# First stage of a recurrent layer with routed feed-forward: the output gate's product with the state computed on GpSimd, one chunk behind the scan

## The chip, the cores and the metric

One Trainium2 chip, all eight cores. Each core runs the same program on its own two sequences of 2048 tokens (4096 rows of 1024 channels); there is no exchange between cores. The metric is device time in microseconds of the slowest core.

## The reference

For rows x of [16, 2048, 1024], cut to what matters:

```python
xn = layernorm(x)
# recurrent part; r = rmsnorm(xn) * norm_w
f = maximum(sigmoid(r @ w_forget.T), 0.9); v = r @ w_input.T
o = sigmoid(r @ w_output.T)
h_t = f_t * h_{t-1} + (1 - f_t) * v_t      # per head of 128: key by value channel
s = xn + o_t * h_t.sum(over value channels)
# feed-forward on the same xn: router argmax picks one of 4 experts
z = gelu(xn @ W1[expert] + b1[expert]) @ Wo + bo + xn
out = x + s * silu(layernorm(z))
```

Since the state is only used summed over the value channels, the kernel carries that sum: with V the sum of a head's values at a step, S = f*S + (1-f)*V for each channel, and y = o*S.

## The kernel before

**Stages.** The first stage (to about 410 us) is the recurrent part and the routing: 8 tiles of 512 tokens (t), each with 8 chunks of 128 channels (one head), so 64 chunks n = 8t + c. The second stage (to 1035 us) is the first feed-forward product over 14 slots of up to 374 tokens of one expert, with the activations gathered by expert and transposed at its start. The last stage is the second product, layer norm and output, 32 units of 128 tokens.

**One chunk of the first stage**, by engine. TensorE (`proj`, L594) computes forget and output gate pre-activations, 8 matmuls of 512 columns each, and `heads` (L603) the head's value sum V, one matmul, into one of two banks `vb`. ScalarE (`gate`, L822) takes the sigmoid into `f_sb[n % 4]` and `o_sb[n % 4]`, [128, 512] f32. GpSimd (`fmax`, L392) clamps f in place. VectorE (`do_chunk`, L948) forms `u_sb` = (f-1)*(-V) (L953, one input in PSUM), runs the scan over the 512 tokens into `s_sb[n % 2]` (L956), copies its last column to `carry` (L964) and multiplies by the output gate into `yfm[t % 2]` in bf16 (L965). One tile later TensorE transposes `yfm` back to token order (`do_Y`, L569), ScalarE evacuates it into `ytm` and SyncE stores it to the DRAM tensor `ysr`.

**Order around it.** Every engine's order is written out by hand. TensorE at chunk q runs forget projection, one `do_Y`, output projection, `heads(q)`, and then what the table `PE_AT` puts there (transposes of the next tiles, value and router products, sort products at chunks 51 and 58). It may write `vb` of chunk q only when VectorE has read that of chunk q-2. VectorE has the next tile's statistics (`stat`), `xr` and `xn` (tables `STAT_AT`, `XR_AT`, `XN_AT`, chunks 2 to 43) and the routing sort in nine parts behind chunks 49, 52, 53, 54, 55, 56, 59, 60 and 61 (`SORT_AT`, L76); part 6 is awaited by TensorE's 32 slot matmuls (L590) after chunk 58, and part 7 yields the indices of the gathers. After chunk 63 VectorE reads the last sort product (`ids`) and then evacuates every other transposed gather into `xT` (L1210).

**GpSimd's queue** (L419): `fmax(n)` for n = 0 to 63; behind n = 47 the eight loads of the first expert weights (`load_w1`); behind each n from 60 two indirect gathers of token rows (`gather`, 42 in all, into 12 buffers); then the other gathers and the later weight loads.

**Semaphores.** `v_y` counts finished products. Three places wait for it: ScalarE's forget gate of chunk q for the product of chunk q-4 (buffers of four), TensorE's `do_Y` for half a tile's products, and so SyncE's stores behind that. `g_fmax` counts the clamps.

Of the kernel before, what the change touches and what calls it, by code (L numbers as in the profile page):

```python
# [10 lines left out]
OP = mybir.AluOpType  # L11
# [3 lines left out]
KC = 8  # L15
T = 4096
TT = 512
# [94 lines left out]
def build_core():  # L112
# [109 lines left out]
    with es:  # L222
# [7 lines left out]
        def sem(name):  # L230
            return es.enter_context(nc.semaphore(name))
# [12 lines left out]
        d_gu = [sem("d_gu%d" % i) for i in range(NU)]  # L244
        d_out = [sem("d_out0"), sem("d_out1")]

        g_prep, g_fmax, g_xnb, g_su = sem("g_prep"), sem("g_fmax"), sem("g_xnb"), sem("g_su")

        v_cst, v_norm, v_y, v_wv = sem("v_cst"), sem("v_norm"), sem("v_y"), sem("v_wv")
        v_var, v_xr, v_rms = sem("v_var"), sem("v_xr"), sem("v_rms")  # L250
        v_oh, v_idx, v_b1 = sem("v_oh"), sem("v_idx"), sem("v_b1")
        v_uF, v_z, v_o = sem("v_uF"), sem("v_z"), sem("v_o")
# [14 lines left out]
        def nth(n, of):  # L267

            return n // of + 1
# [16 lines left out]
        with nc.Block() as block:  # L286
# [85 lines left out]
            def _(g):  # L372
# [19 lines left out]
                def fmax(n):  # L392
                    gf = PJ["f", n]
                    g.wait_ge(pj_F[gf % 3], nth(gf, 3))
                    g.tensor_scalar(f_sb[n % 4][:, :], f_sb[n % 4][:, :], 2.0, FORGET_LB, OP.min, OP.max).then_inc(g_fmax, 1)  # L395

                def gather(b):
                    if b == 0:
                        g.wait_ge(v_idx, 1)
                        g.wait_ge(d_xn, 16 * NT)  # L400
                    if b >= XG:
                        last = TR["G", b - XG, 1]
                        g.wait_ge(tr_R[last % 2], nth(last, 2))
                    g.indirect_dma_start(
                        out=xg[b % XG][:, :], out_offset=None, in_=xnr[:, :],
                        in_offset=bass.IndirectOffsetOnAxis(ap=idx_s[:, b:b + 1], axis=0),
                    ).then_inc(d_g[b % XG], 16)
# [10 lines left out]

                for n in range(NT * KC):  # L419
                    fmax(n)  # L420
                    if n == 47:
                        last = TR["T", NT - 1, KC - 1]
                        g.wait_ge(tr_R[last % 2], nth(last, 2))
                        g.wait_ge(d_xn, 16 * NT)
                        load_w1(0)
                    if n >= 60:
                        gather(2 * (n - 60))
                        gather(2 * (n - 60) + 1)
                for b in range(8, NBK):
                    gather(b)  # L430
                load_rows(1, 6)
# [62 lines left out]
            def _(te):  # L494
# [73 lines left out]

                def do_Y(t, i):  # L569
                    h, sub = i // 4, i % 4  # L570
                    te.wait_ge(v_y, KC * t + 4 * (h + 1))
                    n = TR["Y", t, i]
                    fill_tr(n)
                    for j in range(4):
                        c = 4 * h + j
                        ins = te.transpose(tr[n % 2][:, j * 128:(j + 1) * 128],  # L576
                                           yfm[t % 2][:, c * TT + sub * 128:c * TT + (sub + 1) * 128], ident_bf[:, :])
                    ins.then_inc(tr_R[n % 2], 1)
# [193 lines left out]
            def _(sc):  # L772
# [49 lines left out]
                def gate(q, which, dst):  # L822
                    n = PJ[which, q]
                    sc.wait_ge(pj_R[n % 3], nth(n, 3))
                    if q >= 4 and which == "f":
                        sc.wait_ge(v_y, q - 3)
                    sc.activation(dst[q % 4][:, :], pj[n % 3][:, :], AF.Sigmoid).then_inc(pj_F[n % 3], 1)  # L827

                def others(q):
# [70 lines left out]
            def _(v):  # L900
# [46 lines left out]

                def do_chunk(n):  # L948
                    t, c = n // KC, n % KC
                    go = PJ["o", n]  # L950
                    v.wait_ge(vb_R[n % 2], nth(n, 2))
                    v.wait_ge(g_fmax, n + 1)
                    v.scalar_tensor_tensor(u_sb[n % 2][:, :], f_sb[n % 4][:, :], 1.0, vb[n % 2][:, :],  # L953
                                           OP.subtract, OP.mult).then_inc(vb_F[n % 2], 1)
                    v.drain()
                    v.tensor_tensor_scan(s_sb[n % 2][:, :], f_sb[n % 4][:, :], u_sb[n % 2][:, :],  # L956
                                         0.0 if t % 4 == 0 else carry[:, c:c + 1], OP.mult, OP.add)
                    v.drain()
                    v.wait_ge(pj_F[go % 3], nth(go, 3))
                    if t >= 2 and c == 0:  # L960
                        for i in (KC - 2, KC - 1):
                            last = TR["Y", t - 2, i]
                            v.wait_ge(tr_R[last % 2], nth(last, 2))
                    v.tensor_copy(carry[:, c:c + 1], s_sb[n % 2][:, TT - 1:TT])  # L964
                    v.tensor_tensor(yfm[t % 2][:, c * TT:(c + 1) * TT], o_sb[n % 4][:, :], s_sb[n % 2][:, :],  # L965
                                    OP.mult).then_inc(v_y, 1)
                    if n in STAT_AT:
                        stat(STAT_AT[n])
                    for tile_half in XR_AT.get(n, []):
                        make_xr(*tile_half)  # L970
                    if n in XN_AT:
                        make_xn(*XN_AT[n])
                    if n in SORT_AT:
                        sort_part[SORT_AT[n]]()
# [322 lines left out]
```

## Time and profile before

| | us |
|---|---|
| median of 3 runs | 1517.04 |
| lowest, highest | 1514.11, 1566.47 |
| profiled execution, device time | 1510.63 |
| its span, slowest core (core 1) | 1509.1 |
| spans of the eight cores | 1494.8 to 1509.1 |
| granted TensorE clock of the cores (share of full) | 0.942 to 0.955 |

Engine names in the rows: PE is TensorE's matmul, DVE is VectorE, ACT is ScalarE, POOL is GpSimd; a q behind a name is the engine's queue. Times count from the start of the span. In the order of time each row is an instruction, or a run of like ones (x8), with its start, its duration and in brackets how long the engine had been idle and what released it. Matmuls are pipelined, so neighbouring rows overlap a little; spans on GpSimd are rough. Unless another core is named, rows are of core 1.

### The profile page before, as it was taken

To read this page: it belongs to the slowest core of one execution; us is meant where nothing else is said; L and a number is where in the kernel's file an instruction comes from. 1 tells how busy PE (TensorE), PEld (TensorE's weight loads), DVE (VectorE), ACT (ScalarE), POOL (GpSimd) and SP (SyncE) were. 2 spreads that over 40 slices of the span, in tenths; PEclk is the share of its full clock that TensorE was granted. 3 is DMA by queue.
4 is the path that set the end of the run, shared out by engine and by line. 5 is a ranking of instruction groups with operands and counts; after the bars stand their busy time and mean duration, and the time that the engine had idled before them with its cause. 6 is when DMAs were issued, how large, how long until landed. Compare 5 with 4: busy or idle time off the path is not lost.

```text
span 1509.1 us, 28470 instructions; the slowest of 8 cores (1494.8 to 1509.1 us)
## 1 busy us (share of the span) xinstructions
PE 1383.7 (92%) x8148; PEld 746.9 (49%) x8148; DVE 620.7 (41%) x872; ACT 649.3 (43%) x1062; POOL 438.8 (29%) x386
## 2 busy tenths in 40 slices
PE   2879999997688879999999999999899999999994
PEld 1434445553355546666666666664344444444442
DVE  1367768778711000000000000000079879778875
ACT  4567778642354334444444444442023323232322
POOL 2001111132633100101011010003067767677671
PEclk9978889998799989999999999999999999999997
DMA  9723343191446992849392948467975565476431
GB/s 172 193 68 98 108 134 98 64 158 45 126 134 102 169 145 83 140 86 154 79 179 71 193 112 141 104 121 165 239 250 178 200 213 195 165 251 200 162 127 42
DMA packets 113257, 213.73 MB, mean 142 GB/s; under 512 B 6360, under 2 KB 80224, under 8 KB 111072
## 3 DMA queue, kind: packets, MB, share of 16 engines
q0 software_dynamic: 59904, 109.60, 37.6%
q1 hardware_dynamic: 53216, 102.31, 21.4%
q8 instruction: 85, 1.39, 0.4%
q14 instruction: 52, 0.43, 0.1%
HBM read 193.02 MB, written 67.11 MB: 172 GB/s over the span
## 4 chain that ended last, share of the span: by engine, by line
PE 84%; DVE 4%; DMA 3%; issue 3%; ACT 3%; DVEq 2%; ACTq 1%; another core or an unknown queue 0%; POOL 0%; POOLq 0%
PE bank L687 36%; PE bank L725 29%; PE bank L599 11%; DMA w<-w 2%; PE bank L667 2%; DVE s_sb L956 1%; PE bank L516 1%; PE bank L565 1%; ACT junk L782 1%; PE bank L576 1%; DMA x_a<-x 1%; PE bank L609 1%; DVE u_sb L953 1%; DVE oh_lo L1114 1%; PE bank L540 0%
## 5 line engine op out<-in xcount | busy, mean ns | idle before, releaser
L687 PE MATMUL bank<-xT,w 128*128 128x374 bf16 x3584 | 580.9, 324 | 18.7 <-DMA w<-w 13.9
L687 PEld LDWEIGHTS bank<-xT,w 128*128 x3584 | 351.9, 98 | 235.7 <-issue 26.9
L763 ACT ACTIVATE st<-bank,b1sel 128x374 f32 x448 | 258.0, 576 | 338.5 <-PE bank L687 329.1
L1224 DVE TENSOR_TENSOR yv<-bank,xnb 128x512 f32<-128x512 f32 x64 | 41.2, 686 | 622.1 <-PE bank L725 609.0
L725 PE MATMUL bank<-wo_sb,itB 128*128 128x512 bf16 x1024 | 227.8, 381 | 6.4 <-DMA wo_sb<-wo 6.4
L725 PE MATMUL bank<-wo_sb,itA 128*128 128x512 bf16 x1024 | 225.9, 379 | 2.9 <-issue 2.6
L725 PEld LDWEIGHTS bank<-wo_sb,itB 128*128 128x128 bf16 x1024 | 100.7, 98 | 128.8 <-issue 9.4
L725 PEld LDWEIGHTS bank<-wo_sb,itA 128*128 128x128 bf16 x1024 | 100.0, 98 | 124.3 <-issue 4.1
L410 POOL DMA_DIRECT2D w<-w x64 | 47.7, 774 | 384.1 <-PE bank L687 362.7
L395 POOL TENSOR_SCALAR f_sb<-f_sb 128x512 f32<-128x512 f32 x64 | 49.9, 779 | 314.1 <-ACT f_sb L827 314.1
L896 ACT ACT_TABLE_LOAD x32 | 41.1, 1283 | 223.8 <-DVEq L1245 202.9
L599 PE MATMUL bank<-xrT,wfT 128*128 128x512 bf16 x512 | 131.8, 405 | 1.0 <-ACT wfT L803 1.0
L599 PE MATMUL bank<-xrT,woT 128*128 128x512 bf16 x512 | 130.4, 402 | 1.0 <-ACT woT L803 1.0
L894 ACT ACT_TABLE_LOAD x32 | 41.1, 1283 | 116.8 <-DVEq L1234 103.1
L1251 DVE TENSOR_TENSOR yu<-yu,gz 128x1024 bf16<-128x1024 bf16 x32 | 86.4, 2699 | 11.3 <-issue 8.4
L465 POOL TENSOR_TENSOR xnb<-xnu,bo_rep 128x1024 f32<-128x1024 bf16 x32 | 70.6, 2205 | 40.7 <-DMA xu<-x,idx_u 40.2
L599 PEld LDWEIGHTS bank<-xrT,wfT 128*128 128x128 bf16 x512 | 51.2, 103 | 61.7 <-issue 29.4
L599 PEld LDWEIGHTS bank<-xrT,woT 128*128 128x128 bf16 x512 | 49.9, 102 | 54.0 <-issue 26.4
L466 POOL TENSOR_TENSOR yu<-yu,xnu 128x1024 bf16<-128x1024 bf16 x32 | 73.7, 2305 | 0.0
L470 POOL DMA_INDIRECT out<-zv,idx_u x32 | 40.6, 1267 | 90.8 <-DVE zv L1253 90.0
L953 DVE SCALAR_TENSOR_TENSOR u_sb<-f_sb,bank 128x512 f32<-128x512 f32 x64 | 43.9, 685 | 52.6 <-PE bank L609 26.1
L956 DVE TENSOR_TENSOR_SCAN s_sb<-f_sb,carry,u_sb 128x512 f32<-128x512 f32 x48 | 62.4, 1299 | 4.5
(171 smaller groups left out, 1148.4 us busy)
## 6 DMA issues: line engine op xcount, KB each, us to landing
w<-w POOLq DMA_DIRECT2D x64, 512.0 KB, 22.3
inter<-st SPq DMA_DIRECT2D x32, 1024.0 KB, 12.4
itA<-inter SPq DMA_DIRECT2D x8, 2048.0 KB
itB<-inter SPq DMA_DIRECT2D x7, 2048.0 KB
x_a<-x SPq DMA_DIRECT2D x4, 2048.0 KB, 12.6
xnr<-xn SPq DMA_DIRECT2D x8, 1024.0 KB, 5.6
x_b<-x SPq DMA_DIRECT2D x4, 2048.0 KB, 11.8
ysr<-ytm SPq DMA_DIRECT2D x16, 512.0 KB, 4.3
```

Source lines behind the costliest of these rows:

```text
L395: g.tensor_scalar(f_sb[n % 4][:, :], f_sb[n % 4][:, :], 2.0, FORGET_LB, OP.min, OP.max).then_inc(g_fmax, 1)
L410: g.dma_start(out=w1k[s % 2][k][:, :].rearrange("p (e i) -> p e i", e=E), in_=w1[:, k * 128:(k + 1) * 128, s * ES:(s + 1) * ES].rearrange( ...
L465: g.tensor_tensor(xnb[n % 2][:, :], xnu[b][:, :], bo_rep[:, :], OP.add).then_inc(g_xnb, 1)
L466: g.tensor_tensor(yu[b][:, :], yu[b][:, :], xnu[b][:, :], OP.add).then_inc(g_su, 1)
L599: ins = te.matmul(pj[n % 3][:, :], wT[:, k * D + c * 128:k * D + (c + 1) * 128], xrT[t % 4][:, k * TT:(k + 1) * TT], start=(k == 0), stop= ...
L687: ins = te.matmul(bank[W1BANKS[n % NWB]][:, 0:SW], w1k[s % 2][k][:, bass.ds(v, 128)], xT[:, (j * KC + k) * XS:(j * KC + k) * XS + SW], sta ...
L725: return te.matmul(bank[2 * (u % 4) + half][:, :], it[b][c // 16][:, (c % 16) * TT + (u % 4) * 128:(c % 16) * TT + (u % 4) * 128 + 128], w ...
L763: ins = sc.activation(st[row(c)][:, bass.ds(v, SW)], bank[W1BANKS[n % NWB]][:, 0:SW], AF.Gelu, bias=b1sel[:, j * IC + c:j * IC + c + 1])
L953: v.scalar_tensor_tensor(u_sb[n % 2][:, :], f_sb[n % 4][:, :], 1.0, vb[n % 2][:, :], OP.subtract, OP.mult).then_inc(vb_F[n % 2], 1)
L956: v.tensor_tensor_scan(s_sb[n % 2][:, :], f_sb[n % 4][:, :], u_sb[n % 2][:, :], 0.0 if t % 4 == 0 else carry[:, c:c + 1], OP.mult, OP.add)
L1224: v.tensor_tensor(yv[b][:, half * TT:(half + 1) * TT], bank[2 * (n % 4) + half][:, :], xnb[b][:, half * TT:(half + 1) * TT], OP.add)
L1251: v.tensor_tensor(yu[n % NU][:, :], yu[n % NU][:, :], gz[b][:, :], OP.mult)
```

## The change

The product `yfm = o_sb * s_sb` moves from VectorE's `do_chunk` to GpSimd as `gated(n)`. GpSimd runs it one chunk behind: after `fmax(n)` comes `gated(n - 1)`, and `gated(63)` after the loop, ahead of the gathers from the ninth on. It waits for the output gate, for the scan (new semaphore `v_s`, counted at the drain behind the scan) and, at a tile's first chunk, for the transposes that free `yfm`. Its own count `g_y` takes the place of `v_y` in `do_Y` and in ScalarE's gate. VectorE's scan of chunk n now waits for the product of chunk n-2, which frees `s_sb[n % 2]`. In VectorE's chunk the carry copy stays. No DMA and no matmul is added or removed.

```diff
                 for n in range(NT * KC):
                     fmax(n)
+                    if n >= 1:
+                        gated(n - 1)
                     if n == 47:
...
+                gated(NT * KC - 1)
                 for b in range(8, NBK):
                     gather(b)
...
+                def gated(n):
+                    t, c = n // KC, n % KC
+                    go = PJ["o", n]
+                    g.wait_ge(pj_F[go % 3], nth(go, 3))
+                    g.wait_ge(v_s, n + 1)
+                    if t >= 2 and c == 0:
+                        for i in (KC - 2, KC - 1):
+                            last = TR["Y", t - 2, i]
+                            g.wait_ge(tr_R[last % 2], nth(last, 2))
+                    g.tensor_tensor(yfm[t % 2][:, c * TT:(c + 1) * TT], o_sb[n % 4][:, :], s_sb[n % 2][:, :],
+                                    OP.mult).then_inc(g_y, 1)
...
 do_Y:
-                    te.wait_ge(v_y, KC * t + 4 * (h + 1))
+                    te.wait_ge(g_y, KC * t + 4 * (h + 1))
 gate:
-                        sc.wait_ge(v_y, q - 3)
+                        sc.wait_ge(g_y, q - 3)
 do_chunk:
                     v.drain()
+                    if n >= 2:
+                        v.wait_ge(g_y, n - 1)
                     v.tensor_tensor_scan(s_sb[n % 2][:, :], f_sb[n % 4][:, :], u_sb[n % 2][:, :],
                                          0.0 if t % 4 == 0 else carry[:, c:c + 1], OP.mult, OP.add)
-                    v.drain()
-                    v.wait_ge(pj_F[go % 3], nth(go, 3))
-                    if t >= 2 and c == 0:
...
+                    v.drain().then_inc(v_s, 1)
                     v.tensor_copy(carry[:, c:c + 1], s_sb[n % 2][:, TT - 1:TT])
-                    v.tensor_tensor(yfm[t % 2][:, c * TT:(c + 1) * TT], o_sb[n % 4][:, :], s_sb[n % 2][:, :],
-                                    OP.mult).then_inc(v_y, 1)
```

## Rows read from the trace of the kernel before

**Rows 1.** Page, parts 1 and 4: busy time by engine, and the chain that ended last.

```profile
PE 1383.7 (92%) x8148; PEld 746.9 (49%) x8148; DVE 620.7 (41%) x872; ACT 649.3 (43%) x1062; POOL 438.8 (29%) x386
...
PE 84%; DVE 4%; DMA 3%; issue 3%; ACT 3%; DVEq 2%; ACTq 1%; another core or an unknown queue 0%; POOL 0%; POOLq 0%
```

**Rows 2.** Windows: start:end, length, busy us of PE, PEld, DVE, ACT, POOL; clock, DMA.

```profile
160.00:200.00 40.00, 40.00 (x243) 19.55 (x242) 32.05 (x51) 28.45 (x53) 5.09 (x8) 0.81 0.29 93
340.00:360.00 20.00, 17.32 (x93) 8.14 (x90) 17.53 (x50) 7.88 (x14) 6.19 (x5) 1.00 0.25 55
360.00:370.00 10.00, 3.23 (x35) 2.51 (x36) 8.77 (x12) 0.00 (x0) 0.59 (x1) 0.50 0.00 0
```

**Rows 3.** Order of time, VectorE, 316 to 404 us: start, us, line; [idle before <-releaser].

```profile
316.38 0.69 DVE L953 SCALAR_TENSOR_TENSOR u_sb<-f_sb,bank 128x512 f32<-128x512 f32 x1 [2.90 <-POOL f_sb L395]
...
320.84 0.69 DVE L953 SCALAR_TENSOR_TENSOR u_sb<-f_sb,bank 128x512 f32<-128x512 f32 x1 [1.36 <-PE bank L609]
...
374.03 0.69 DVE L953 SCALAR_TENSOR_TENSOR u_sb<-f_sb,bank 128x512 f32<-128x512 f32 x1 [0.77 <-PE bank L609]
...
403.79 1.28 DVE L956 TENSOR_TENSOR_SCAN s_sb<-f_sb,carry,u_sb 128x512 f32<-128x512 f32 x1
```

**Rows 4.** Order of time, TensorE, 92 to 392 us: its waits for VectorE.

```profile
92.51 1.01 PE L516 MATMUL bank<-ident_bf,xr 128*128 128x128 bf16 x8 [3.37 <-DVEq L928]
...
132.19 0.68 PE L516 MATMUL bank<-ident_bf,xr 128*128 128x128 bf16 x8 [0.53 <-DVEq L928]
...
367.35 2.40 PE L590 MATMUL bank<-r_slot,oh_lo 128*128 128x84 bf16 x32 [5.60 <-DVEq L1129]
...
391.76 0.38 PE L609 MATMUL bank<-vs_bf,sel_bf 128*128 128x512 bf16 x1 [2.54 <-DVE u_sb L953]
```

**Rows 5.** Order of time, TensorE of core 0, at the stage's end.

```profile
414.36 1.01 PE L667 MATMUL bank<-ident_bf,xg 128*128 128x128 bf16 x8 [9.99 <-DVE xT L1210]
```

**Rows 6.** Order of time, VectorE, chunks 50 and 51.

```profile
327.44 1.44 DVE L956 TENSOR_TENSOR_SCAN s_sb<-f_sb,carry,u_sb 128x512 f32<-128x512 f32 x1
...
329.09 0.68 DVE L965 TENSOR_TENSOR yfm<-o_sb,s_sb 128x512 bf16<-128x512 f32 x1
329.69 0.68 DVE L953 SCALAR_TENSOR_TENSOR u_sb<-f_sb,bank 128x512 f32<-128x512 f32 x1
330.46 1.28 DVE L956 TENSOR_TENSOR_SCAN s_sb<-f_sb,carry,u_sb 128x512 f32<-128x512 f32 x1
331.89 0.15 DVE L964 COPY carry<-s_sb 128x1 f32<-128x1 f32 x1
```

**Rows 7.** Order of time, GpSimd, in the last stage.

```profile
1122.03 2.16 POOL L465 TENSOR_TENSOR xnb<-xnu,bo_rep 128x1024 f32<-128x1024 bf16 x1
1124.12 2.13 POOL L466 TENSOR_TENSOR yu<-yu,xnu 128x1024 bf16<-128x1024 bf16 x1
```

**Rows 8.** Order of time, GpSimd, clamps in the first stage.

```profile
327.19 0.61 POOL L395 TENSOR_SCALAR f_sb<-f_sb 128x512 f32<-128x512 f32 x1 [2.92 <-ACT f_sb L827]
...
352.38 0.93 POOL L395 TENSOR_SCALAR f_sb<-f_sb 128x512 f32<-128x512 f32 x1 [3.28 <-ACT f_sb L827]
356.27 4.32 POOL L395 TENSOR_SCALAR f_sb<-f_sb 128x512 f32<-128x512 f32 x1 [2.96 <-ACT f_sb L827]
```

**Rows 9.** Order of time, VectorE, in the last stage.

```profile
1113.90 0.90 DVE L1251 TENSOR_TENSOR yu<-yu,gz 128x1024 bf16<-128x1024 bf16 x1 [0.26 <-issue]
...
1122.47 4.34 DVE L1251 TENSOR_TENSOR yu<-yu,gz 128x1024 bf16<-128x1024 bf16 x1 [0.26 <-issue]
```

**Rows 10.** Order of time, VectorE, two sort operations of 32 columns.

```profile
352.76 0.59 DVE L1084 TENSOR_SCALAR work<-sm 128x32 f32<-128x32 f32 x1
353.43 0.18 DVE L1086 TENSOR_SCALAR work<-work 128x32 f32<-128x32 f32 x1
```

**Rows 11.** Order of time, GpSimd, the seventh gather.

```profile
393.60 0.97 POOL L404 DMA_INDIRECT xg<-xnr,idx_s  x1 [0.16 <-issue]
```

**Rows 12.** Waits: engine line <- whom: us in total, times, longest.

```profile
POOL xg L404 <- PE bank L667: 34.6, 15, 6.6
```

More of the change, by code:

```diff
@@ L245, in build_core @@
         d_out = [sem("d_out0"), sem("d_out1")]
-        g_prep, g_fmax, g_xnb, g_su = sem("g_prep"), sem("g_fmax"), sem("g_xnb"), sem("g_su")
-        v_cst, v_norm, v_y, v_wv = sem("v_cst"), sem("v_norm"), sem("v_y"), sem("v_wv")
+        g_prep, g_fmax, g_y, g_xnb, g_su = sem("g_prep"), sem("g_fmax"), sem("g_y"), sem("g_xnb"), sem("g_su")
+        v_cst, v_norm, v_s, v_wv = sem("v_cst"), sem("v_norm"), sem("v_s"), sem("v_wv")
         v_var, v_xr, v_rms = sem("v_var"), sem("v_xr"), sem("v_rms")
@@ L949, in do_chunk @@
                     t, c = n // KC, n % KC
-                    go = PJ["o", n]
                     v.wait_ge(vb_R[n % 2], nth(n, 2))
@@ L955, in do_chunk @@
                     v.drain()
+                    if n >= 2:
+                        v.wait_ge(g_y, n - 1)
                     v.tensor_tensor_scan(s_sb[n % 2][:, :], f_sb[n % 4][:, :], u_sb[n % 2][:, :],
                                          0.0 if t % 4 == 0 else carry[:, c:c + 1], OP.mult, OP.add)
-                    v.drain()
-                    v.wait_ge(pj_F[go % 3], nth(go, 3))
-                    if t >= 2 and c == 0:
-                        for i in (KC - 2, KC - 1):
-                            last = TR["Y", t - 2, i]
-                            v.wait_ge(tr_R[last % 2], nth(last, 2))
+                    v.drain().then_inc(v_s, 1)
                     v.tensor_copy(carry[:, c:c + 1], s_sb[n % 2][:, TT - 1:TT])
-                    v.tensor_tensor(yfm[t % 2][:, c * TT:(c + 1) * TT], o_sb[n % 4][:, :], s_sb[n % 2][:, :],
-                                    OP.mult).then_inc(v_y, 1)
                     if n in STAT_AT:
```

## Prediction, made before the changed kernel ran

> **What bounds the kernel now.** I read the page first. TensorE is busy for 92% of the span and holds 84% of the chain that ended last; VectorE holds 4% of it [rows 1]. So a move from VectorE to GpSimd can pay only where VectorE ends a wait. Next I read the busy time in stretches. From 160 to 200 us TensorE is busy without a gap, and VectorE for 32 of 40 us; and the stretches around it look alike. From 340 to 360 us VectorE is at 17.5 of 20 us and TensorE no longer full; from 360 to 370 TensorE is busy for only 3.2 of 10 us [rows 2]. This is the end of the first stage: chunks 49 to 63 carry the routing sort on VectorE. Before chunk 49 VectorE still waited 1.36 us for TensorE; before chunk 59 it waited 0.77 us; otherwise it runs on from 321 to 406 us, and TensorE waits for it (2.54 us for the heads of chunk 63; on core 0 9.99 us for VectorE's first xT copy) [rows 3 to 5]. Some 85 us, 15 chunks, are where this change counts. Elsewhere there are two early waits of TensorE for xr, 3.37 and 0.53 us [rows 4].
>
> **What is removed.** The cycle of a chunk is read from VectorE's order of time [rows 6]: u_sb at 329.69, scan at 330.46 (1.28 us), carry copy at 331.89. In chunk 50 the product starts at 329.09 and the next chunk's u_sb at 329.69. So its duration says 0.68 us but it costs the chain 0.60, since neighbours overlap; I count 0.60 per chunk.
>
> **What is added on GpSimd.** No row shows a GpSimd product of two 128x512 f32 tiles. The nearest are its two-input operations of 128x1024, 2.16 and 2.13 us [rows 7]; half of that is 1.07. Below lies the one-input operation of the same size on GpSimd, 0.61 us [rows 8]; above, the full 2.13. I take 1.1 us, because the operation and input count are those of the first pair. GpSimd then has some 0.6 + 1.1 = 1.7 us per chunk in a cycle of 2.9 to 5 us, so it is not the bound by itself.
>
> **Whether the two engines run side by side.** The rows say they don't. In the last stage VectorE's bf16 product of 128x1024 takes 0.90 us at 1113.90 but 4.34 us at 1122.47, where two GpSimd products run from 1122.03 to 1126.25; it ends 0.56 us after the second [rows 7, 9]. In the sort, a VectorE operation on only 32 columns that takes 0.18 us at 353.43 takes 0.59 at 352.76, and ends with GpSimd's clamp, which ran from 352.38 to 353.31. The other way round, a clamp (0.61 us) takes 4.32 us at 356.27, while VectorE makes the one-hot tiles of the sort [rows 8, 10]. The scan is held too: 1.44 instead of 1.28 us at 327.44, where a clamp runs from 327.19 to 327.80 [rows 6, 8]. u_sb, with one input in PSUM, keeps its 0.68 us.
> The Trainium skill has this as a rule (SBUF — State Buffer, section "SBUF: two separate sides"): a VectorE operation with two SBUF inputs, or in a two-port mode, and a GpSimd operation share one port pair, held exclusively for the whole instruction. The trace agrees for the 4.34 us row; the 0.16 us on the scan is less than the rule's 0.36 (from 327.44 to 327.80). By the rule a plain chunk below loses 0.3 us, by that row some 0.1, which over the plain chunks shifts the sum by under 1 us.
>
> **The sum over chunks 49 to 63.** Let e be the end of a scan. The carry copy starts at e+0.15, the next u_sb then at e+0.22, the next scan at e+1.0 [rows 6]. The delayed product of this chunk starts on GpSimd at about e+0.2 (0.05 us more than the copy, for the signal to another engine: an estimate), if the clamp of the next chunk is done, which it is here, and ends at e+1.3.
> - Plain chunks 50, 51, 62: the next scan is held 0.3 us; net 0.3 - 0.6 = -0.3 each (-0.6 if nothing collides).
> - Sort chunks 49 and 52: their first sort operations read PSUM or reduce one tensor and slip by; the first that is held is due at about e+0.6, so 0.7 us is lost: +0.1 each.
> - Sort chunks 53 to 56: the next operation is a small or large SBUF one at e+0.2, and that or its follower waits about 1.0 us: +0.4 each.
> Chunks 49 to 56 come to 2x0.1 - 2x0.3 + 4x0.4 = +1.2 us. Chunks 57 and 58 are worth nothing: behind chunk 56 TensorE must do the 32 slot matmuls and the projections of chunk 59, and VectorE already waits 0.77 us for it [rows 3]. Chunks 59, 60, 61 have sort parts again, +0.4 each; chunk 62 gives -0.3 and chunk 63, with nothing but PSUM reads behind it, -0.6: together +0.3. Sum: +1.5 us.
>
> **The rest of the first stage** I cost at nothing. Early, TensorE's wait of 3.37 us becomes 0.6 shorter, because the product of chunk 5 waits on GpSimd behind the clamp of chunk 6, whose gate comes only after the wait; but the second wait (0.53 us) follows a stretch of xr operations which are held, and it takes the 0.6 back. In the middle each product on GpSimd holds one of the xr or xn operations for up to 1.1 us, 28 times (two halves each of seven tiles, for xr and for xn), less 0.6 x the number of chunks; VectorE's 20% idle time there hides it. If that cover were gone, it would cost up to 28 x 1.1 = 31 us.
>
> **GpSimd's queue.** Each product stands behind the clamp of the next chunk. At chunk 47 the eight w1 loads now start 1.1 us later, and with them the clamp of chunk 48, for which VectorE already waits 2.90 us [rows 3]; VectorE then has 1.36 us of idle time ahead of chunk 49, so this is hidden with 0.2 us to spare. From chunk 60 two gathers follow each step. Gather 6, issued at 393.60 us [rows 11], now stands behind the product of chunk 62, which needs its scan, at about 403; gathers 8 to 41 stand behind the product of chunk 63 (about 407). So they come up to 13 us later. TensorE takes them three a round, and over the 42 gathers GpSimd waits 34.6 us for TensorE to free their buffers [rows 12]: the queue runs ahead by more than it now falls back, and the first three gathers, which TensorE needs at once, are issued before. This hides it; without that cover it costs the 13 us. SP's queue is passed by nothing: stores of ysr wait for the evacuations, which have at least four chunks of lead. No DMA is added. The scan's new wait for the product two chunks back, and ScalarE's gate for the product four back, are met before they are asked.
>
> **Forecast.** Profiled execution: 1510.63 us (span 1509.1); plus 1.5 gives 1512.1. The median of the runs is 6.4 us higher than the profiled one, 1517.04; plus 1.5 gives 1518.5 us. No difference that can be measured; about 2%, 30 us, is what a measurement of this kernel can tell from no change.
>
> **Rivals.**
> - Side by side: VectorE and GpSimd don't hold each other for f32 tiles. For it speaks that most scans keep their 1.28 us; against it the four rows named. Then 13 chunks x 0.6 = 7.8 us and up to 0.6 early are won: 1508.6 to 1509.2 us.
> - Worse collisions: clamp and product back to back hold VectorE as the two products of the last stage did, 1.7 instead of 1.1 us, at each of the seven sort chunks 53 to 56 and 59 to 61, and the product takes 1.3 us instead of 1.1: +0.8 us each, and as much at the plain ones. With the 1.5 this is +7 to +11: about 1527 us.
> - The queue: the late gathers are not hidden. It decides if gather b arrives after TensorE has finished the round before it. Its price is at most the delay, 407 - 393.6 = 13 us: 1530 us.
> - VectorE becomes the bound in the middle (the one on the other side). Its load rises from 32 of 40 us; it decides if held operations come to more than 8 us in 40, which needs every xr, xn, scan and stat group to be held. At the full price of 31 us: 1548 us. Against it: 20% idle, and TensorE asks for xr only two chunks after it is made.
> By another page of the Trainium skill (GPSIMD Engine Reference, section "4.1 Engine selection") an elementwise operation of two inputs belongs on VectorE, being about twice as fast there; in the rows it is 1.1 against 0.68 us, and it matters here only through the holds.
>
> **Chances.** Forecast case, 1513 to 1523: 0.6. Side by side: 0.15. Worse collisions: 0.13. Queue: 0.05. VectorE the bound: 0.05. Anything else: 0.02. The range takes in the first three and the queue's edge, 1507 to 1530; the runs' own spread of a few us lies in it. Faster by over 2%: 0.02; within 2%: 0.93; slower: 0.05, nearly all from the last rival.
>
> **What would show it.** Right: product on GpSimd at 1.0 to 1.3 us; scan to scan in plain chunks 2.5 to 2.6 us instead of 2.9 to 3.0; sort operations of 0.2 us stretched to 1.0; VectorE's last scan within 3 us of 403.8 [rows 3]; gathers from the seventh on near 404 to 408 us with no longer waits of TensorE for them. Wrong: VectorE waiting for g_y, TensorE idle between 160 and 320 us, or chunk 63 more than 5 us earlier or later.

## The result and the profile after

The changed kernel took 1520.89 us (median of 42 runs), the kernel before 1512.27 us in as many runs beside it. The ratio is 1.0049, 95% interval 1.0031 to 1.0067: some 7.4 us slower. The forecast was +1.5 us and no difference that can be measured. The loss lies within the 2% that the forecast counted as no difference, but it is clear of the noise and about five times the sum. On a second chip, where TensorE's granted clock in this kernel was higher, the same kernel came out at 1.0108 (1.0080 to 1.0137), so the sum was off in more than one term.

The profiled execution of after took 1528.74 us on the device (span 1527.2, core 2). First its page, parts 1 and 4, which answer to [rows 1]:

```profile
PE 1389.5 (91%) x8148; PEld 749.0 (49%) x8148; DVE 585.2 (38%) x808; ACT 648.2 (42%) x1062; POOL 514.5 (34%) x450
...
PE 82%; DVE 5%; DMA 4%; ACT 2%; issue 2%; DVEq 2%; another core or an unknown queue 1%; ACTq 1%; POOL 0%; SPq 0%; POOLq 0%
```

VectorE's busy time fell by 35.5 us, from 620.7 to 585.2, and GpSimd's rose by 75.7, where 64 x 1.1 would be 70. Summed over the instructions of VectorE between its first and last scan, the product left out, the median core has 227.2 us before and 247.4 after: 20.2 us of VectorE's other instructions being longer (xr 5.1, xn 3.8, scans 1.9, the rest, mostly the sort's work tiles, 9.4). The new operation (from the view of all instructions that touch yfm):

```profile
L406 POOL TENSOR_TENSOR yfm<-o_sb,s_sb x64: 1261/1272/2556, 71.6 to 415.1; 128x512 bf16<-128x512 f32 x64
```

Its duration is 1.27 us, the upper half of what I had expected, and up to 2.56 us where it collides. Now the sort chunks on VectorE in order of time, against [rows 6, 10]:

```profile
327.41 1.67 DVE L995 TENSOR_TENSOR sm<-lg_all,sm 128x32 f32<-128x32 f32 x3
...
332.04 1.28 DVE L972 TENSOR_TENSOR_SCAN s_sb<-f_sb,carry,u_sb 128x512 f32<-128x512 f32 x1 [0.16 <-issue]
333.44 0.15 DVE L975 COPY carry<-s_sb 128x1 f32<-128x1 f32 x1
333.61 0.69 DVE L967 SCALAR_TENSOR_TENSOR u_sb<-f_sb,bank 128x512 f32<-128x512 f32 x1
334.46 1.39 DVE L972 TENSOR_TENSOR_SCAN s_sb<-f_sb,carry,u_sb 128x512 f32<-128x512 f32 x1 [0.16 <-issue]
...
351.06 1.25 DVE L1066 TENSOR_TENSOR work<-work 128x14 f32<-128x14 f32 x1
...
358.06 1.09 DVE L1095 TENSOR_SCALAR work<-work 128x32 f32<-128x32 f32 x1
```

In the plain chunk the scans now start 2.42 us apart instead of 3.02, as the removed 0.6 says. In sort chunks one small operation per product swells to 1.1 to 1.3 us (14 columns at 351.06), where its neighbours take 0.2. In the middle of the stage it is the conversions of x that swell. Groups by line, VectorE, from 65 to 320 us in before, then from 65 to 324 us in after, both on core 2:

```profile
L925 DVE TENSOR_SCALAR xr<-x_b,stt 128x1024 bf16<-128x1024 f32 x16 | 13.2, 866 | 0.7 <-issue 0.6
L935 DVE TENSOR_SCALAR xn<-x_b,stt 128x1024 bf16<-128x1024 f32 x16 | 13.1, 861 | 0.2
```

```profile
L940 DVE TENSOR_SCALAR xr<-x_b,stt 128x1024 bf16<-128x1024 f32 x16 | 15.8, 1031 | 1.1 <-issue 1.0
L950 DVE TENSOR_SCALAR xn<-x_b,stt 128x1024 bf16<-128x1024 f32 x16 | 17.6, 1143 | 0.2
L967 DVE SCALAR_TENSOR_TENSOR u_sb<-f_sb,bank 128x512 f32<-128x512 f32 x49 | 33.6, 686 | 64.3 <-PE bank L624 34.1 <-POOL f_sb L395 27.8 <-issue 2.3
```

Here xn went in the mean from 861 to 1143 ns and xr from 866 to 1031, while u_sb, which reads one input from PSUM, stayed at 686.

The second thing that is new lies behind the last scan, where the forecast saw nothing. TensorE of core 2 in order of time, at the start of the second stage:

```profile
418.54 1.82 PE L702 MATMUL bank<-xT,w 128*128 128x374 bf16 x8
420.20 0.61 PE L591 MATMUL bank<-ident_bf,yfm 128*128 128x128 bf16 x8
433.20 0.58 PE L591 MATMUL bank<-ident_bf,yfm 128*128 128x128 bf16 x4 [12.39 <-ACT ytm L835]
```

By this view TensorE stands for 12.39 us behind the evacuation of ytm. ScalarE, which makes it, stands too:

```profile
424.16 0.57 ACT L778 ACTIVATE st<-bank,b1sel 128x374 f32 x1 [4.77 <-remote]
432.47 0.58 ACT L835 COPY ytm<-bank 128x512 bf16<-128x512 bf16 x1 [7.74 <-remote]
```

What ScalarE's last wait is for can be read from the order in which its queue moves on. It waits first for the store that frees ytm (L832) and then for TensorE's transposes (L834). On this core the first is over at 424.18 us, the second only here (chain that ended last, 416 to 436 us):

```profile
424.20 8.19 another core or an unknown queue
432.39 0.02 issue
432.41 0.02 ACTq L834
```

TensorE's count for the first four transposes arrives at 432.39 us, though the profile puts their start at 420.20. So the rows of TensorE don't show when this work was really done, and the store is not what ScalarE waits for.

And GpSimd in the same stretch, against [rows 11]:

```profile
400.83 1.75 POOL L406 TENSOR_TENSOR yfm<-o_sb,s_sb 128x512 bf16<-128x512 f32 x1 [1.26 <-DVEq L974]
402.73 1.01 POOL L416 DMA_INDIRECT xg<-xnr,idx_s  x1
404.05 0.95 POOL L416 DMA_INDIRECT xg<-xnr,idx_s  x1 [0.31 <-issue]
405.02 0.94 POOL L395 TENSOR_SCALAR f_sb<-f_sb 128x512 f32<-128x512 f32 x1
410.67 1.27 POOL L406 TENSOR_TENSOR yfm<-o_sb,s_sb 128x512 bf16<-128x512 f32 x1 [4.71 <-DVEq L974]
412.08 1.76 POOL L416 DMA_INDIRECT xg<-xnr,idx_s  x1
...
415.11 1.28 POOL L406 TENSOR_TENSOR yfm<-o_sb,s_sb 128x512 bf16<-128x512 f32 x1
416.55 0.98 POOL L416 DMA_INDIRECT xg<-xnr,idx_s  x1 [0.16 <-issue]
...
427.84 0.95 POOL L416 DMA_INDIRECT xg<-xnr,idx_s  x1 [0.30 <-issue]
```

The seventh gather is at 412.08 us instead of 393.60 (the latter on core 1); gathers 9 to 18 follow at 1.25 us each until 428.8. The gap was on cores 0 to 3 (8.3, 10.2, 12.4 and 13.4 us in all), on none of cores 4 to 7, and on no core of before. Core 2 makes the sum plain: from the first to the last scan 334.7 us before and 341.4 after, +6.7; gap +12.4; together 19.1 of the 21.5 us by which its span grew (1505.7 to 1527.2).

For the experiments I use distances inside a core, as the median over the eight cores, in us. "Sort" is the scan of chunk 49 to that of chunk 63. "Gather 14" is when the 14th gather is issued, counted from VectorE's first xT copy (range over the cores), and "gaps" are TensorE's gaps of over 1 us that begin 1 to 17 us behind that copy, on how many cores more than 2 us of them. The profiles of "GpSimd's product 8 columns" and of "last five on VectorE" are of executions in the slower state, in which the cores of one die or of both take longer at a lower granted clock.

| kernel | first scan to 48 | sort | gather 14 | gaps | ratio, 95% interval |
|---|---|---|---|---|---|
| before, first profile | 246.6 | 82.6 | -6.8 to -1.8 | none | |
| changed, first profile | 250.0 | 86.3 | +8.7 to +9.0 | 4 cores, 8.3 to 13.4 | 1.0049 (1.0031 to 1.0067) |
| before, again | 232.0 | 82.8 | -4.6 to -1.8 | none | |
| changed, again | 239.4 | 86.1 | +8.7 to +9.0 | 4 cores, 8.1 to 9.1 | 1.0108 (1.0080 to 1.0137) |
| GpSimd's product 8 columns | 244.6 | 79.2 | +6.4 to +6.6 | 4 cores, 7.4 to 8.7 | 0.9983 (0.9948 to 1.0018) |
| VectorE's product 8 columns | 229.2 | 78.9 | -5.2 to +0.1 | none | 0.9958 (0.9920 to 0.9996) |
| sort chunks' products on VectorE | 240.7 | 82.7 | +8.7 to +9.0 | 4 cores, 7.1 to 10.5 | 1.0081 (1.0047 to 1.0115) |
| GpSimd only from chunk 48 | 232.6 | 86.3 | +8.7 to +9.0 | 4 cores, 9.2 to 10.6 | 1.0074 (1.0044 to 1.0104) |
| GpSimd only up to chunk 47 | 240.0 | 83.1 | -7.1 to -1.9 | none | 1.0023 (0.9991 to 1.0055) |
| wait ahead of u_sb | 239.7 | 86.0 | +8.7 to +9.0 | 4 cores, 11.5 to 13.5 | 1.0093 (1.0058 to 1.0127) |
| late release | 230.5 | 82.0 | +7.7 to +7.9 | 6 cores, 8.5 to 16.1 | 1.0026 (0.9992 to 1.0060) |
| late release, last five on VectorE | 231.1 | 80.8 | -8.7 to -1.9 | none | 0.9967 (0.9934 to 1.0000) |
| last five on VectorE | 241.0 | 85.7 | -6.5 to -1.9 | 1 core, 2.5 | 1.0043 (1.0016 to 1.0070) |

The first column also moves with the granted clock (246.6 and 232.0 us for one and the same kernel), so it is compared only among profiles of one clock; the second hardly does.

The traces hold one thing more about the gaps. A core's 42 gathers report 672 landings (16 each). Some cores' traces hold nearly all of them, others only part: of the profiled execution of after, cores 4 to 7 hold 666 to 672, cores 0 to 3 only 352 to 522. Over all fourteen profiles every core with a gap of more than 2 us holds 306 to 534 of them, and no core that holds 560 or more has such a gap. Cores with such holes and early gathers have none either, but for the 2.5 us in the last row: in before, cores 0 to 3 hold 336 to 474. So in these profiles the gap comes only where gathers are late and the core's records are incomplete. Every execution on record lists spans and clocks of its cores, so none is shown to have run without recording, and whether the gap would be there without it stays open.

### The profile page after: what moved, and what is told of

It is laid out like the page before. It is cut to its first block, busy times and chain, and to the rows that moved or that the text cites. A ratio compares the mean times of both kernels' runs of the same rounds, so it can differ in the third digit from the quotient of the medians.

```text
span 1527.2 us, 28596 instructions; the slowest of 8 cores (1489.9 to 1527.2 us)
## 1 busy us (share of the span) xinstructions
PE 1389.5 (91%) x8148; PEld 749.0 (49%) x8148; DVE 585.2 (38%) x808; ACT 648.2 (42%) x1062; POOL 514.5 (34%) x450
## 4 chain that ended last, share of the span: by engine, by line
PE 82%; DVE 5%; DMA 4%; ACT 2%; issue 2%; DVEq 2%; another core or an unknown queue 1%; ACTq 1%; POOL 0%; SPq 0%; POOLq 0%
PE bank L702 36%; PE bank L740 29%; PE bank L614 11%; DMA w<-w 2%; DVE s_sb L972 1%; PE bank L682 1%; PE bank L580 1%; PE bank L531 1%; DMA x_b<-x 1%; ACT junk L797 1%; PE bank L591 1%; DMA x_a<-x 1%; DVE u_sb L967 1%; PE bank L624 1%
## 5 line engine op out<-in xcount | busy, mean ns | idle before, releaser
L702 PE MATMUL bank<-xT,w 128*128 128x374 bf16 x3584 | 582.6, 325 | 21.5 <-DMA w<-w 15.9
L614 PE MATMUL bank<-xrT,wfT 128*128 128x512 bf16 x512 | 136.1, 416 | 1.5 <-ACT wfT L818 1.0
L406 POOL TENSOR_TENSOR yfm<-o_sb,s_sb 128x512 bf16<-128x512 f32 x64 | 89.2, 1394 | 76.1 <-DVEq L974 76.0
L481 POOL TENSOR_TENSOR yu<-yu,xnu 128x1024 bf16<-128x1024 bf16 x32 | 69.8, 2181 | 0.0
## 6 DMA issues: line engine op xcount, KB each, us to landing
itA<-inter SPq DMA_DIRECT2D x8, 2048.0 KB, 10.6
```

The lines of the kernel that those rows point to most:

```text
L406: g.tensor_tensor(yfm[t % 2][:, c * TT:(c + 1) * TT], o_sb[n % 4][:, :], s_sb[n % 2][:, :], OP.mult).then_inc(g_y, 1)
L481: g.tensor_tensor(yu[b][:, :], yu[b][:, :], xnu[b][:, :], OP.add).then_inc(g_su, 1)
L614: ins = te.matmul(pj[n % 3][:, :], wT[:, k * D + c * 128:k * D + (c + 1) * 128], xrT[t % 4][:, k * TT:(k + 1) * TT], start=(k == 0), stop= ...
L702: ins = te.matmul(bank[W1BANKS[n % NWB]][:, 0:SW], w1k[s % 2][k][:, bass.ds(v, 128)], xT[:, (j * KC + k) * XS:(j * KC + k) * XS + SW], sta ...
```

## Experiments

### The product cut to 8 columns, on GpSimd and on VectorE

My theory: the loss is VectorE's instructions that wait while GpSimd multiplies. Rival: it is the new order and its semaphores (scan waits for product, product waits behind clamp). In the changed kernel:

```diff
-g.tensor_tensor(yfm[t % 2][:, c * TT:(c + 1) * TT], o_sb[n % 4][:, :], s_sb[n % 2][:, :], OP.mult)
+g.tensor_tensor(yfm[t % 2][:, c * TT:c * TT + 8], o_sb[n % 4][:, 0:8], s_sb[n % 2][:, 0:8], OP.mult)
```

> The changed kernel with every GpSimd product cut from 512 columns to 8; the rest of yfm keeps old data, all waits and the order of both queues are unchanged. Measure: from the start of VectorE's first scan to the start of its last (chunk 63), median of the eight cores; 333.8 us in the kernel before, 339.2 us in the changed one. Theory A (the products hold VectorE's operations): the holds are gone and the 0.6 us per chunk is won, in the 11 chunks from 49 on that aren't hidden: 325 to 329 us, and the kernel 4 to 9 us faster than before (ratio about 0.996). Theory B (the loss comes from the new waits and from the order in GpSimd's queue: ScalarE's gate, the clamp and the gathers stand behind a product that waits for the scan): 337 to 339 us, ratio 1.004 as for the changed kernel.

And the same edit of v.tensor_tensor in the kernel before:

> The kernel before, with VectorE's product cut to 8 columns (the rest of yfm keeps old data); GpSimd does only its clamps. It prices what the product costs where it was. By the sum of the prediction 0.6 us per chunk on the chain, chunks 57 and 58 hidden: first scan to last 333.8 - 0.5 x 11 to 13 = 327 to 328 us, ratio 0.995 to 0.997. Theory A: about the same as the narrow product on GpSimd, within 1.5 us. Theory B: 10 us shorter than that one. If the product costs nothing where it was, 333 to 334 us and a ratio of 1.000.

By the measure that I had named, first scan to last, the two took 328.8 and 312.8 us. The first is in the range of theory A; but the second is 16 us shorter than the first and not within 1.5 us of it, which is what theory B had said. The two profiles have different granted clocks (0.922 to 0.948 against 0.966 to 0.976), and most of the difference lies before chunk 48 (244.6 and 229.2), so for the first 48 chunks the pair decides nothing. The sort hardly moves with the clock: 79.2 and 78.9 us. With a product that takes 0.20 us on GpSimd, the changed order is as fast in these chunks as VectorE rid of its product, and 7.1 us faster than the changed kernel. So waits and semaphores are not the loss there; the length of GpSimd's instruction is. The pair also bounds what the idea can win: with the product free of charge the kernel gains 0.42% (0.04 to 0.80).

### The product done twice

```diff
+g.drain()
+g.tensor_tensor(scr[:, :], o_sb[n % 4][:, :], s_sb[n % 2][:, :], OP.mult)
 g.tensor_tensor(yfm[t % 2][:, c * TT:(c + 1) * TT], o_sb[n % 4][:, :], s_sb[n % 2][:, :],
```

> The changed kernel with a second product of the same size right ahead of each one on GpSimd, into a scratch tile. Theory A: each of the nine sort chunks loses another 1.3 us and each plain one 1.2 us, since the two run back to back and VectorE doesn't get in between: first scan to last 339.2 + 14 to 18 = 353 to 357 us, and the kernel 12 to 20 us slower than the changed one (ratio 1.013 to 1.018). Theory B: what stands behind GpSimd's queue comes 1.3 us later once, not once per chunk: 339 to 343 us, ratio 1.005 to 1.008.

Ratio 1.0567 (1.0481 to 1.0653); first to last scan 395.5 us where I had expected 353 to 357. The sort chunks took 96.5 us, 10.2 more than in the changed kernel: 0.7 us per chunk, right in sign but little more than half of the 1.2 to 1.3 expected. The largest part of the rest is one stall. GpSimd in order of time, core 4:

```profile
327.63 6.02 POOL L425 DMA_DIRECT2D w<-w  x8
333.63 0.67 POOL L396 TENSOR_SCALAR f_sb<-f_sb 128x512 f32<-128x512 f32 x1
370.90 1.26 POOL L408 TENSOR_TENSOR scr<-o_sb,s_sb 128x512 bf16<-128x512 f32 x1 [36.60 <-issue]
```

Behind its eight loads of w1 GpSimd does one clamp and then stands for 36.6 us, though scan and gate of that chunk were done. The profile names nobody that it waits for, but the edit put a second thing there besides the product, the drain (L407):

```profile
L407 POOLq DRAIN  x64: 34/594/42707, 73.5 to 473.3; - x64
```

Its longest instance, 42.7 us, is this one. On each of the eight cores it lasts 35.3 to 42.7 us and ends 0.37 us after the last of the 128 landings (16 for each load) of w1. So it is the drain that waits, and it waits until the loads issued ahead of it have landed. From the scan of chunk 48 to that of chunk 49 the cores took 32.6 to 39.7 us, 3.2 in the changed kernel. The ratio of this run, from three executions, says nothing on the product's price, and a doubled product without a drain was not run.

### Products of the sort chunks back on VectorE

```diff
+ON_V = {49, 52, 53, 54, 55, 56, 59, 60, 61}
-gated(n - 1)
+if n - 1 not in ON_V:
+    gated(n - 1)
```

In chunks of ON_V the product stands behind the carry copy on VectorE as before; readers of yfm wait for the one or the other semaphore.

> The changed kernel, with the product put back on VectorE in the nine chunks that have a part of the sort behind them (49, 52 to 56, 59 to 61). All others stay on GpSimd. Theory A: the sort chunks cost what they did before; the plain ones 50, 51, 62 and 63 gain 0.4 to 0.5 us each; chunks 0 to 48 keep what they lost by the held xr and xn operations (1.5 to 2 us): first scan to last 333 to 335 us, ratio 0.999 to 1.002. Theory B: the loss is spread over all chunks by the waits, so less than half of it goes: 337 to 339 us, ratio 1.003 to 1.005.

Sort is back at 82.7 us, the value of before: all that the sort chunks lost is gone. From chunk 50 to 51 0.66 us are saved (2.36), but on core 0 VectorE then waits 0.92 us for TensorE before chunk 52, and over all 14 chunks nothing is won. But the kernel is not faster than the changed one: 1.0081. So the sort, where I had placed the whole change, isn't the larger part of it.

### Where along the kernel: chunks 48 on, chunks up to 47, and the wait

Three kernels beside the changed one on one chip: ON_V = 0 to 47, ON_V = 48 to 63, and the changed kernel with VectorE's new wait ahead of u_sb:

```diff
 v.wait_ge(g_fmax, n + 1)
+if n >= 2:
+    v.wait_ge(g_y, n - 1)
 v.scalar_tensor_tensor(u_sb[n % 2][:, :], f_sb[n % 4][:, :], 1.0, vb[n % 2][:, :],
                        OP.subtract, OP.mult).then_inc(vb_F[n % 2], 1)
 v.drain()
-if n >= 2:
-    v.wait_ge(g_y, n - 1)
```

> The changed kernel as it stands, timed beside the next three on one chip. Ratio to the kernel before 1.005 (1.003 to 1.007); from the scan of chunk 49 to that of chunk 63 about 86 us against 82.7 in the kernel before.

> VectorE does the products of chunks 0 to 47, GpSimd those of chunks 48 to 63. Theory A, the sort makes the loss: scan 49 to scan 63 takes 86 us as in the changed kernel, and the ratio is 1.003 to 1.005. Theory B, the first 48 chunks make it, where VectorE's product lay in slack and only the waits and the held instructions are new: the ratio is 1.000 to 1.002, since GpSimd's product still costs the sort's chunks 3 us that the later stages swallow.

> GpSimd does the products of chunks 0 to 47, VectorE those of chunks 48 to 63. Theory A: scan 49 to scan 63 is back at 82.7 us and the ratio is 0.999 to 1.001. Theory B: 82.7 us too, but the ratio is 1.003 to 1.006, and the scans of chunks 12, 32 and 48 come later after the first scan than in the kernel before at the same granted clock.

> The changed kernel with VectorE's wait for the product of two chunks earlier placed ahead of u_sb instead of between u_sb and the scan; by then the product is long done. If the wait itself costs what the trace seems to show, 0.07 us in each chunk between u_sb and scan, 64 chunks give back at most 4.5 us where VectorE is on the path and the ratio is 1.003 to 1.004, with plain chunks (50, 51) 0.07 us shorter from scan to scan. If the wait is free and only the held instructions cost, nothing moves: 1.005.

The changed kernel: 1.0108. Chunks 48 on alone: 1.0074. Chunks up to 47 alone: 1.0023. The two parts add up to 0.97%, the whole is 1.08%. Neither theory of mine was right as it stood: the late chunks carry most, but with a sort of only 3.5 us more than before they can't make 11 us. The table shows the rest: the gap behind the xT copy is there with 48 on and gone with up to 47. Chunks up to 47 alone bear out the place that theory B named, not its price: chunk 48's scan comes 8.0 us later than in before (240.0 against 232.0) and the last scan 7.4, yet the kernel is only 3.5 us slower, so a part of what the first stage loses doesn't reach the end.

The wait's place: 1.0093 (1.0058 to 1.0127), the same as the changed kernel within the intervals. Sort 86.0, plain chunks 2.42 us apart as without the edit. The 0.07 us between u_sb and scan are paid ahead of u_sb instead; they win nothing.

### The late release

If the held instructions are the loss, the product should run beside instructions that it doesn't hold: u_sb and scan. In chunks with further work on VectorE the scan is reported only behind that work:

```diff
-v.drain().then_inc(v_s, 1)
+late = n in STAT_AT or n in XR_AT or n in XN_AT or n in SORT_AT
+v.drain() if late else v.drain().then_inc(v_s, 1)
 v.tensor_copy(carry[:, c:c + 1], s_sb[n % 2][:, TT - 1:TT])
 ...
+if late:
+    v.drain().then_inc(v_s, 1)
```

Beside it ran the kernel before, for a profile at the same granted clock.

> The kernel before, unchanged, for a profile at the granted clock of this chip beside those of the last four runs. Ratio 1.000. If the first 48 chunks lose because VectorE's held instructions cost more than the product that left, the scan of chunk 48 comes 232 to 233 us after the first scan here, as where VectorE kept those products, against 239.4 in the changed kernel, and the scans of chunks 49 to 63 take 82.7 us.

> The changed kernel, but in the chunks that carry further work on VectorE (statistics, xr, xn, sort) the scan is reported to GpSimd after that work instead of ahead of it, so that the product runs beside u_sb and scan of the next chunk and beside no conversion. Theory A, held instructions are the loss: xr and xn take 1.53 us a pair again instead of 2.5 to 2.8, the sort's small operations 0.2 instead of 1.0 to 1.3, scan 49 to scan 63 takes 79 to 80 us as with the narrow product, scan 48 comes at 230 to 233 us, and the ratio is 0.996 to 0.999. Rival B, the product holds whatever VectorE runs beside it: then u_sb and the scans take 1 us longer instead, scan 49 to 63 stays near 86 us and the ratio is 1.008 to 1.011. Rival C, the later product is the new wait: TensorE waits for yfm ahead of its transposes and ScalarE ahead of its gates, conversions are short again, and the ratio is 1.00 to 1.01.

VectorE by line from 65 to 310 us on core 0: the kernel before again, the changed one again, the late release:

```profile
L925 DVE TENSOR_SCALAR xr<-x_b,stt 128x1024 bf16<-128x1024 f32 x16 | 12.4, 817 | 0.7 <-issue 0.6
L935 DVE TENSOR_SCALAR xn<-x_b,stt 128x1024 bf16<-128x1024 f32 x16 | 12.6, 828 | 0.2
L956 DVE TENSOR_TENSOR_SCAN s_sb<-f_sb,carry,u_sb 128x512 f32<-128x512 f32 x34 | 43.8, 1289 | 3.2
```

```profile
L940 DVE TENSOR_SCALAR xr<-x_b,stt 128x1024 bf16<-128x1024 f32 x16 | 17.8, 1155 | 1.1 <-issue 1.0
L950 DVE TENSOR_SCALAR xn<-x_b,stt 128x1024 bf16<-128x1024 f32 x16 | 16.1, 1044 | 0.2
```

```profile
L940 DVE TENSOR_SCALAR xr<-x_b,stt 128x1024 bf16<-128x1024 f32 x16 | 12.8, 841 | 1.1 <-issue 1.0
L950 DVE TENSOR_SCALAR xn<-x_b,stt 128x1024 bf16<-128x1024 f32 x16 | 12.7, 833 | 0.2
L967 DVE SCALAR_TENSOR_TENSOR u_sb<-f_sb,bank 128x512 f32<-128x512 f32 x50 | 34.4, 688 | 54.8 <-POOL f_sb L395 39.5 <-PE bank L624 7.8 <-issue 7.6
L972 DVE TENSOR_TENSOR_SCAN s_sb<-f_sb,carry,u_sb 128x512 f32<-128x512 f32 x34 | 47.0, 1382 | 5.6 <-issue 5.3 <-POOL yfm L406 0.3
```

xr 817, 1155, 841 ns; xn 828, 1044, 833. The holds are gone, u_sb pays nothing (688), and a scan 0.09 us. One product beside a scan, VectorE and then GpSimd:

```profile
159.83 0.69 DVE L967 SCALAR_TENSOR_TENSOR u_sb<-f_sb,bank 128x512 f32<-128x512 f32 x1 [0.35 <-issue]
160.68 1.42 DVE L972 TENSOR_TENSOR_SCAN s_sb<-f_sb,carry,u_sb 128x512 f32<-128x512 f32 x1 [0.17 <-issue]
```

```profile
159.75 1.28 POOL L406 TENSOR_TENSOR yfm<-o_sb,s_sb 128x512 bf16<-128x512 f32 x1 [1.54 <-DVEq L989]
```

The product covers all of u_sb and the scan's first 0.35 us. u_sb keeps its 0.69, the scan takes 1.42 instead of 1.28: 0.14 us more, not the 0.35 of a full hold. The Trainium skill (SBUF — State Buffer, section "Who interferes with whom") says that a VectorE instruction with at most one SBUF input, outside the two-port modes, doesn't contend with GpSimd; u_sb agrees.

First scan to chunk 48 is 230.5 us against 232.0 in before and 239.4 in the changed kernel: theory A holds for the first 48 chunks, and the last scan is 3.4 us ahead of before's. The sort took 82.0 us, not the 79 to 80 expected: the last step, chunk 62 to 63, takes 5.4 us where before takes 2.9. Yet the ratio is 1.0026, not 0.996 to 0.999. The gap is there on six cores, the six with incomplete records (349 to 501 of 672 landings). The first xT copy to the last transpose of gathered rows takes 91.5 us where before takes 81.1.

### The last five products on VectorE, with and without the late release

With products on GpSimd in chunks 59 to 63, gathers stand in its queue behind products that wait for scans. ON_V = {59, ..., 63} takes them out of the way.

> As the late release, and the products of chunks 59 to 63 stay on VectorE, so that GpSimd's gathers wait for no product. Theory A, the gathers that come behind products are what the late release still loses: the first 59 chunks keep their gain of 4 to 5 us, the scan of chunk 63 comes 4 to 5 us earlier than in the kernel before, the stretch from the first xT copy to the last G transpose is 81 us as in the kernel before (91.5 with the late release), and the ratio is 0.996 to 0.998. Rival B, the second stage's start is bound by w1's transfer, whose issue behind chunk 47 moves little: the first stage is 4 to 5 us shorter, that stretch 85 us, and the ratio is 0.999 to 1.001.

> The changed kernel with the products of chunks 59 to 63 alone on VectorE. Theory A, late gathers are part of the loss: the stretch from the first xT copy to the last G transpose is 81 to 82 us instead of 85.7, TensorE shows no gap of 2 to 13 us in the first 16 us after that copy, and the ratio is 1.005 to 1.008 where the changed kernel had 1.011. Rival: the gaps come by chance of the core, the stretch stays at 85 to 86 us and the ratio is 1.009 to 1.011, less the 0.8 us that the held instructions of chunks 59 to 61 cost.

GpSimd of core 2 with the late release and the last five on VectorE, against the gathers of after above; its first xT copy is at 391.6 us:

```profile
382.61 1.36 POOL L427 DMA_INDIRECT xg<-xnr,idx_s  x1 [0.31 <-issue]
...
393.92 0.95 POOL L427 DMA_INDIRECT xg<-xnr,idx_s  x1 [0.56 <-issue]
397.20 0.94 POOL L427 DMA_INDIRECT xg<-xnr,idx_s  x1 [2.33 <-PE bank L695]
404.58 0.95 POOL L427 DMA_INDIRECT xg<-xnr,idx_s  x1 [6.43 <-PE bank L695]
```

The seventh gather is at 382.61 us, 9 us ahead of the copy. The gaps are gone. The four kernels form a square of two edits, each timed against before on its chip:

| | all products on GpSimd | last five on VectorE |
|---|---|---|
| release behind the scan | 1.0108 | 1.0043 |
| late release | 1.0026 | 0.9967 |

Down a column the late release gives 0.82 and 0.76%; along a row the last five on VectorE give 0.65 and 0.59%. By the intervals of the four ratios each of these differences is uncertain by 0.4 to 0.5%. Each is worth some 0.6 to 0.8%, whichever way the other stands, and together (1.41%) they are more than the whole loss of 1.08%. The rows hold more than the gathers' time: with the late release the edit also shortens the sort by 1.2 us (82.0 to 80.8), without it by 0.4. For the last five alone I had expected 81 to 82 us from the xT copy to the last transpose; the median was 85.6 (cores 0 to 3: 81.4, 81.5, 81.4 and 84.3; cores 4 to 7: 86.8 to 96.3), and the ratio is just below the 1.005 to 1.008 expected; the rival's 1.009 to 1.011 lies outside its interval. With both edits the kernel is at 0.9967 (0.9934 to 1.0000): 1499.27 against 1506.20 us, about 5 us better than before at the edge of what can be told; the interval also takes in the 0.999 of the rival. Of the first stage's 4.2 us (first to last scan 314.9 against 319.1) some is given back behind it, where the first xT copy to the last transpose takes 82.7 us instead of 81.1.

## Why the prediction was right and wrong

It said "no difference" and was inside the range, with the right mechanism (the two engines hold each other) and a sum that was too small: 1.5 us against 7.4. Two terms that it put at nothing, the middle and GpSimd's queue, are where the loss is; the time lies in the range because the range took in the rivals. Its own sign of being wrong, chunk 63 more than 5 us later, was met: first to last scan took 339.2 us instead of 333.8. Step by step:

- **Removed, 0.60 us a chunk:** right. Scans of plain chunks come 2.42 us apart instead of 3.02, where I had said 2.5 to 2.6, since the next scan was held by 0 to 0.1 us and not by 0.3.
- **Added on GpSimd, 1.1 us:** mis-sized. It took 1.27 us. Halving the 128x1024 operation of [rows 7] gave too little; that one has bf16 inputs, this one two f32 inputs, but whether this is the reason no run shows.
- **Held sort operations, a loss of 0.4 us each:** right in kind, small in size. The operation behind the copy took 1.1 to 1.3 us instead of 0.2, near the forecast 1.0, and chunks 49 to 56 lost 2.0 us in the first pair (39.5 to 41.5) instead of 1.2. "Chunks 57 and 58 are worth nothing" failed: chunk 56 to 59 took 1.4 us more (13.9 to 15.3).
- **Chunks 59 to 63, +0.3 us:** right in sum, +0.2, not in its parts: the four steps changed by +0.8, -0.7, +0.6 and -0.5.
- **The middle, held but hidden:** this step failed. I had counted "up to 1.1 us, 28 times" and hid it behind VectorE's 20% of idle time. The holds came, smaller than priced: xr and xn took 9.0 us more in the first profile, not 31. But the idle time was read at a granted clock of 0.81 [rows 2]. At 1.00 the kernel before has less of it, core 0, 160 to 200 us:

```profile
160.00:200.00 40.00, 37.67 (x266) 19.96 (x265) 33.73 (x54) 33.31 (x64) 6.70 (x8) 1.00 0.46 153
```

VectorE is at 33.7 us of 40, TensorE no longer full. There the first 48 chunks lose 7.4 us (232.0 to 239.4); at the first chip's clock 3.4. Of either, 1.25 us is chunk 48's clamp behind the w1 loads, and chunk 49 regains it, as the prediction had said. That the rest is the held conversions is shown by the late release, which brings them back to 841 and 833 ns and chunk 48 to 230.5. An average of 80% also doesn't say when VectorE idles: chunks 10, 19 and 44 come 0.5 to 0.7 us later behind the one before (4.32 to 4.82, 4.37 to 4.98, 4.69 to 5.41).
- **The early wait, "0.6 shorter":** wrong in its detail. I had the second half of xr behind chunk 5; it stands behind chunk 4, beside that chunk's product. Chunk 5's scan came 1.0 us later in the median, not earlier.
- **GpSimd's queue, "hidden":** this step failed too. It is 12.4 of 19.1 us on core 2, and 0.6% against 0.8% for the held instructions in the square. The delay was about right: the seventh gather stood 12 to 17 us ahead of the first xT copy and now stands 1.8 ahead; it was at 412 us on core 2, 404 to 408 forecast. I looked for TensorE waiting for rows, and no row shows it. What shows is a gap of 8 to 13 us on four cores of one die, in which ScalarE waits for a count of TensorE and TensorE's next rows wait for ScalarE. That my price of "at most 13 us" is near the gap's size is luck, since it was worked out from another wait; its chance of 0.05 was too low. The first three gathers being early was no cover for an effect of the others.
- **The rivals:** "worse collisions" (+7 to +11) is nearest in size, 7.4 us, but its place was wrong. The queue rival is what happened besides the forecast; side by side is excluded by the pair with 8 columns (7.1 us in the sort) and by the conversions of 1.03 to 1.16 us. VectorE as the bound in the middle happened in small.

Why TensorE's count comes so late while GpSimd issues gathers back to back is not settled. The store that frees ytm's buffer isn't late: on core 3 that of tile 6 was issued at 394.6 us and landed 2.8 us later, and the evacuation of tile 7 began at 431.55. That late gathers are needed for the gap is shown by where it occurs: in all seven profiles of the table whose 14th gather comes 6 us or more behind the xT copy, on four or six cores each, and in the six where it comes at the copy or ahead of it not at all, but for 2.5 us on one core. One of the seven has the product cut to 8 columns, so the product's own length isn't needed. That late gathers are enough is not shown: the gap is only on cores whose records are incomplete, and the doubled product, whose 14th gather comes 14 to 16 us behind, has it on two cores only (7.8 and 5.4 us) though six have such holes. How much of the 0.6% belongs to the kernel and how much to its being recorded no run here separates.

## What to carry to other kernels

An operation that leaves VectorE for GpSimd takes VectorE's time all the same, if what runs beside it are conversions or small operations on SBUF tiles; release it so that it runs beside instructions that read PSUM. Behind it look at what its queue does next: here the gathers queued behind the products cost 0.6%, nearly as much as the held instructions (0.8%). A drain added on a queue that has issued DMAs waits for them to land, and an experiment that adds one measures that. Before a gap is put down to the kernel, see whether it stands only on cores whose traces have holes. And idle time that is to hide something must be read at the clock at which the kernel runs elsewhere too, and in the very chunk where it is needed.

## What was new about the hardware

- A GpSimd product of two f32 tiles of 128x512 takes 1.27 us and holds a VectorE conversion f32 to bf16 of 128x1024 (0.82 to 1.16 us in the mean) and operations of 14 to 32 columns (0.2 to 1.25 us), but not u_sb with an input in PSUM (0.69) and the scan only by 0.09 to 0.14 us, although both of the scan's inputs lie in SBUF.
- Gathers 7 to 18 issued beside ScalarE's first gelu activations, most of them 1.25 us apart, went with gaps of TensorE of 7 to 16 us in sum, only on cores whose traces hold 534 or fewer of the 672 landings; issued ahead of them they went with none but one of 2.5 us.
- A drain on GpSimd right behind its own eight loads of w1 of 512 KB each lasted 35 to 43 us and ended 0.37 us after their last landing, on every core.
